# One value slab split in the preparation instead of in the first item, and one VectorE operation moved ahead of another

### What is the reference?

```python
ln_out = _ln(hidden_states, ln_w, ln_b)
q = _ln(_fp8_linear_pertensor(ln_out, wq, ...).reshape(b, s, g, hpg, d), qln_w, qln_b)
k = _ln(_fp8_linear_pertensor(ln_out, wk, ...).reshape(b, s, g, d), kln_w, kln_b)
v = _fp8_linear_pertensor(ln_out, wv, ...).reshape(b, s, g, d)
core = _gqa(q, k, v).reshape(b, s, nh * d)
qx = _ln(_fp8_linear_pertensor(ln_out, wqx, ...).reshape(b, s, g, hpg, d), qxln_w, qxln_b)
kx, vx = jnp.split(jnp.einsum('bsi,oi->bso', cond, w_kv_x), 2, axis=-1)
kx = _ln(kx.reshape(b, sc, g, d), kxln_w, kxln_b)
xout = _gqa(qx, kx, vx.reshape(b, sc, g, d)).reshape(b, s, nh * d)
catq = _div_clamp_fp8(jnp.concatenate([core, xout], axis=-1), proj_smooth)
return jnp.einsum('bsi,oi->bso', catq, wproj) * (proj_in_scale * proj_w_scale)
```

### What was edited?

The heads of slab 15 are formed on ScalarE in the preparation, between the rounding of the second token half's copies and the second context value heads, and its tails on GpSimd right ahead of item 0. Apart from that, VectorE forms the first context value tails ahead of the sums of item 1 and no longer behind them.

```diff
@@ ScalarE, item
-                if i == 0:
-                    straight_heads(15)
                 if i in QUANT_ITEMS:
                     inputs_out(*QUANT_ITEMS[i])
                 quantise_in(i)
@@ ScalarE, preparation
             context_value_heads(0)
             ln_out(1)
+            straight_heads(15)
             context_value_heads(1)
             w_evacuate(12)
@@ VectorE, preparation
             w_tail(11)
+            context_value_tails(0)
             sums(1)
             dve.wait_ge(s["pow_done"], 1)
             add_eps(1)
-            context_value_tails(0)
             context_value_tails(1)
@@ GpSimd, item
                 if project_next:
                     power(i + 2)
-                if i == 0:
-                    straight_tails(15)
                 if i == 2:
                     key_heads(1)
@@ GpSimd, preparation
             key_heads(0)
             key_tails(0)
+            straight_tails(15)
             item(0, 0)
```

### Where does the old version spend its time?

One profiled execution on the slowest core, in us unless ns is written; L12 is line 12 of the kernel. 1 busy time (PEld: TensorE's weight loads), 2 busy tenths in 40 slices (PEclk: granted clock), 3 DMA queues, 4 the chain that ended last, 5 costly groups with the idle time before them and its releaser, 6 DMA issues.

```text
span 527.8 us, 12520 instructions
## 1 busy us (share of the span) xinstructions
PE 482.5 (91%) x4278; PEld 386.4 (73%) x4285; DVE 437.5 (83%) x998; ACT 390.1 (74%) x1090; POOL 324.9 (62%) x372
## 2 busy tenths in 40 slices
PE   5878886999999999999999999999999885999993
PEld 5567665887888888888888888888877753567753
DVE  4759766999998999899988999989999888966633
ACT  3748566999988888888787887788887855666640
POOL 0507448789776766667666677667775610877750
PEclk9969997999999999999999999999999999999998
DMA  8526294111120000000000000001012221534226
GB/s 271 166 78 195 92 219 141 42 42 41 44 79 1 2 1 2 1 2 2 1 1 2 2 1 2 2 1 42 2 42 91 70 82 41 189 88 104 83 69 212
DMA packets 16448, 33.61 MB, mean 64 GB/s; under 512 B 2845, under 2 KB 9505, under 8 KB 16386
## 3 DMA queue, kind: packets, MB, share of 16 engines
q1 hardware_dynamic: 14178, 27.69, 17.0%
q0 software_dynamic: 2208, 5.12, 3.4%
HBM read 25.46 MB, written 6.16 MB: 60 GB/s over the span
## 4 chain that ended last, share of the span: by engine, by line
PE 61%; DVE 14%; POOL 7%; DMA 6%; issue 6%; ACT 3%; SPq 3%; POOLq 0%; DVEq 0%; ACTq 0%
PE ps L392 48%; PE ps L491 6%; PE ps L542 4%; POOL sums L1882 3%; DMA ring<-in_wall 2%; PE ps L548 2%; SPq L351 2%; DVE wlo L1188 2%; DVE xn L1261 1%; DMA ring<-sums 1%; POOL rstd L1794 1%; DVE var L1252 1%; DMA ring<-in_wp 1%; DVE negmax L1285 1%; DMA phi<-rows,xn 1%
## 5 line engine op out<-in xcount | busy, mean ns | idle before, releaser
L1809 POOL TENSOR_SCALAR late<-late,rinv 128x256 f32<-128x256 f32 x128 | 71.2, 569 | 79.7 <-DVE rinv L1293 79.7
L392 PE MATMUL ps<-whi,xq 128*128 128x128 f16 (+1 forms) x512 | 93.5, 249 | 5.5 <-issue 4.7
L392 PE MATMUL ps<-wlo,xq 128*128 128x128 bf16 (+1 forms) x512 | 90.3, 250 | 0.0
L1800 POOL TENSOR_TENSOR qklo<-q,late 128x512 bf16<-128x512 f32 x64 | 74.6, 1166 | 11.5 <-DVE late L1273 11.5
L928 ACT ACTIVATE late<-ps,negmax 128x256 f32<-128x256 f32 x128 | 59.6, 472 | 27.1 <-DVE negmax L1285 26.7
L1794 POOL TENSOR_TENSOR rstd<-var,mhalf 128x10 f32<-128x10 f32 x32 | 63.1, 1971 | 17.3 <-DVE var L1256 17.3
L823 ACT ACTIVATE q<-ps,aff 128x512 f32<-128x512 f32 (+1 forms) x96 | 68.9, 720 | 1.5 <-PE ps L491 1.4
L392 PE MATMUL ps<-late,vuse 128*128 128x256 f32 x256 | 67.9, 392 | 0.9 <-ACT late L823 0.8
L392 PE MATMUL ps<-phi,catq 128*128 128x256 f16 (+1 forms) x272 | 64.3, 282 | 3.2 <-DVE plo L1218 1.6
L392 PE MATMUL ps<-plo,catq 128*128 128x256 bf16 (+1 forms) x262 | 61.0, 278 | 0.0
L392 PEld LDWEIGHTS ps<-whi,xq 128*128 128x128 f16 x512 | 50.9, 99 | 9.6 <-issue 4.9
(11 more groups left out here) (204 smaller groups left out, 1328.1 us busy)
## 6 DMA issues: line engine op xcount, KB each, us to landing
ring<-in_wall SPq DMA_DIRECT2D x16, 512.0 KB, 4.8
ring<-in_ffn SPq DMA_DIRECT2D x11, 512.0 KB, 3.6
ring<-in_wp SPq DMA_DIRECT2D x8, 512.0 KB, 3.8
ring<-sums SPq DMA_DIRECT2D x8, 256.0 KB, 4.7
rows<-stage SPq DMA_DIRECT2D x2, 768.0 KB
x_sb<-in_x SPq DMA_DIRECT2D x2, 512.0 KB, 7.2
vxhi<-phi SPq DMA_DIRECT2D x4, 256.0 KB, 5.6
vxlo<-plo SPq DMA_DIRECT2D x4, 256.0 KB, 5.5
```

Of the source, the lines that this page charges most:

```text
L392: return nc.tensor.matmul(o, lhsT, rhs, start=start, stop=stop, **k)
L1800: PL.tensor_tensor(qklo[:, cols], q32[:, cols], qk[:, cols], ALU.subtract).then_inc(s["qlo_done"], 1)
L1809: last = PL.tensor_scalar(prob[:, cols], prob[:, cols], rinv[:, n:n + 1], 1.0, ALU.mult, ALU.mult)
```

### How fast was the old version?

| | |
|---|---|
| device time of the profiled execution | 529.65 us |
| its span | 527.8 us |
| TensorE busy | 482.5 us (91%) |
| VectorE busy | 437.5 us (83%) |
| ScalarE busy | 390.1 us (74%) |
| GpSimd busy | 324.9 us (62%) |
| TensorE busy in 79 to 88 us, granted clock | 4.22 of 9 us, 0.82 |
| TensorE busy in 100 to 112 us, granted clock | 12.00 of 12 us, 1.00 |
| TensorE's longest wait in 66 to 108 us | 4.8 us, for GpSimd's query tails (line 1800) |

### What did the forecast say?

The prediction took GpSimd to set the pace where the change acts. Gains of 4.7 us in item 1 and 0.9 us in the preparation sum to 5.6 us, less 0.3, giving 523.2 us, range 520.8 to 525.8.

### Faster or slower?

The edit saved 1.3% of the run time.

The kernel after takes 522.67 us, the median of four runs (520.04 to 523.86), against 528.83 us for the kernel before on the same chip: a ratio of 0.987, with a 95% interval of 0.9839 to 0.9901. It is faster by 6.2 us.

What follows compares the result with a forecast made beforehand.

Steps and rivals of the forecast that it cites:

- GpSimd sets the pace of item 1: In attention item 1, GpSimd's work was taken to set the pace; item 1 carried 6.9 us too much.
- The tails as five microseconds in front of the query tails: In item 1, GpSimd's late slab tails, 81.05 to 86.06 us, precede the query tails, for which TensorE stands 4.8 us.
- Item 1 at 13.3 us, 4.7 us gained: Item 1 falls from 18.0 to about 13.3 us; its softmax starts some 2.2 us later behind the normalisation than item 2's.
- the 0.3 us taken off the sum: Allowance given back from the summed gain of 5.6 us.
- The preparation, 0.9 us: Second context value product starts 1.6 us earlier; its heads queue behind the moved slab heads on ScalarE, leaving about 0.9 us.
- The strongest way to a slower end: Slab lands after 57 us, holding up context value heads; GpSimd's tails slow VectorE; about 530.5 us; slower given 0.03.
- The shift carries through: Items after item 1 are dense on TensorE and should carry the gained time through.

### Why was the prediction right, and where its reason fell short?

**The main cause.** The gain comes from item 1 of the attention, which fell from 18.01 to 12.67 us, and there from when GpSimd could form the late slab's tails. Before, these tails had to wait for ScalarE's heads of the same slab, and the heads stood in ScalarE's list behind its split of a projection slab that only landed at 79.71 us, although the value slab itself had long been there. This is ScalarE's line for the heads before:

```profile
80.24 1.32 ACT L823 ACTIVATE whi<-ring,wscale 128x512 f16<-128x512 f32 x2
```

So GpSimd stood 3.94 us and then, at 81.05 us, began five microseconds of tails in front of the query tails that TensorE needed. With the heads formed in the preparation and the tails left in item 0, item 1 took 14.07 us; with those tails also held until the projection slab was split, as before, 18.50 us; with the tails free but ScalarE given 1.3 us of needless copies at the old place, 14.11 us. By these profiled executions 3.94 of the 5.34 us are the tails' early start, and the other 1.40 us are that they leave item 0 altogether.

These sizes stand on one execution each. The median times point the same way, but by less. With the tails left in item 0 the ratio to the kernel before was 0.9921 (0.9895 to 0.9948), and with them also held 0.994 (0.9916 to 0.9964): about 1 us apart and within noise, where item 1 of the two profiles differs by 4.43 us. The profiled execution of the held tails, 528.15 us, was the second slowest of ten, and what item 1 took in the others is not known. With the needless copies the ratio was 0.9891 (0.986 to 0.9923), which leaves no room for ScalarE's time on the heads as the main cause.

**GpSimd sets the pace of item 1: right.** After, TensorE's wait of 4.8 us for the query tails is gone. With TensorE's wait filled by needless matmuls and the tails left late, item 1 still took 17.59 us.

**The tails as five microseconds in front of the query tails: the step whose reason fell short.** The prediction put the excess of item 1 down to the place of this piece in GpSimd's list. It did not ask why the piece began only at 81.05 us, when GpSimd had been idle for 3.94 us; the releaser was ScalarE's heads of the slab. Begun without that wait, the same tails took 3.80 us (76.49 to 80.29), and left in item 0 they cost 1.40 of the 5.34 us. The forecast did not suffer from this, and that much of it is luck: the change takes away the wait and the tails alike, and the gain was reckoned from the lengths of items 1 and 2 and not from the tails.

**Item 1 at 13.3 us, 4.7 us gained: mis-sized, 12.67 us and 5.34 us.** ScalarE's softmax did start 2.27 us later behind the normalisation than in item 2 (79.83 - 75.37 against 90.23 - 88.04), as forecast with 2.2 us; but item 1 was only 1.69 us longer than item 2 (12.67 against 10.98). Part of the delay was made up right behind: ScalarE's squares followed the start of the softmax by 2.46 us in item 1 (82.29 - 79.83) and by 3.24 us in item 2 (93.47 - 90.23), where ScalarE stood 0.36 us for TensorE; in item 1 TensorE had done the projection of item 3 by then. These 0.6 us of item 1, and the 0.3 us taken off the sum, make up most of what the measured 6.2 us has over the 5.3 us forecast.

**The clock was left out of the sum, at little cost.** Before, TensorE's granted clock fell from 1.00 to 0.50, that is from 2.4 to 1.2 GHz, in the wait of 4.8 us, and the matmuls behind it ran at half speed until 91.5 us; after, it stayed at 1.00. This is the stretch before (PE busy, PEld, DVE, ACT, POOL, granted clock, DMA share, GB/s):

```profile
84.00:92.00 8.00, 4.55 (x33) 3.71 (x34) 4.99 (x9) 4.45 (x16) 7.92 (x11) 0.57 0.57 196
```

Held at 1.00 by the needless matmuls, the clock gave back 0.42 us of item 1, because TensorE then waited 0.25 and 1.01 us for GpSimd; the time of that kernel, 528.0 against 528.35 us, shows no gain clear of noise. The Trainium skill, "TensorE: Matmul & The Clock Gate", section Terms, puts the penalty at about the throttled time times the share of the clock that is lost; by that, an estimate from this row is 8 us x (1 - 0.57) = 3.4 us. The measurement decides: 0.42 us here, where another engine was the next limit.

**The preparation, 0.9 us: it held in the profiled execution, 0.95 us, and rests on a landing.** VectorE's order alone made the preparation 1.55 us shorter (ratio of the times 0.9974, 0.995 to 0.9997); with the slab's heads ahead of the context value heads on ScalarE, the gain depends on when the slab lands. In the four profiled executions that have both the slab's heads and VectorE's new order in the preparation, ScalarE's slab heads started 3.94, 4.15, 4.20 and 4.69 us behind the squares of item 1, and the preparation was 0.95, 0.74, 0.68 and 0.18 us shorter than before: each microsecond of later landing takes about one from the gain, and 0.95 us came with the earliest landing of the four. The times do not tell the whole change (0.987, 0.9839 to 0.9901) from the slab's move alone (0.9889, 0.985 to 0.9928).

**The strongest way to a slower end** asked for a slab that lands after 57 us and for VectorE slowed by GpSimd's tails. It did not come. The slab's heads started between 54.55 and 55.70 us in the five profiled executions that form them in the preparation, and beside the tails VectorE's context value tails took 0.68 us at 62.66 us, as without them. None of VectorE's operations there has both inputs in SBUF, so a slowing of such operations was not put to the test.

**The shift carries through: right.** From the squares of item 1 to the end of the attention the kernel after is 6.36 us shorter, against 6.29 us for the preparation and item 1 together; the 0.3 us by which the sum was cut were not lost.

### What carries over to other kernels?

Where an engine starts a costly piece late, read who released it before pricing the piece: here a short operation stood in another engine's list behind a wait for an unrelated transfer, and moving it gave 3.94 of 5.34 us in the profiled executions. Work whose data has long landed belongs ahead of waits for later transfers. And a gain that is put behind a transfer's landing, as in the preparation here, varies from execution to execution by as much as the landing does (0.18 to 0.95 us here).

### What did the runs show of the hardware?

VectorE's key tails (128x256, both inputs in SBUF) took 0.42 us when they started 0.08 us ahead of GpSimd's query tails and 1.42 us when GpSimd started 0.01 us ahead; GpSimd's operation took 1.36 us in the first case and 1.15 us in the second. The Trainium skill, "SBUF — State Buffer", section Who interferes with whom, says that the order of issue decides who blocks; the trace agrees.

TensorE's clock does not fall behind every wait of a given length: behind a wait of 1.61 us for the same context value tails it read 0.52 in 55 to 58 us in the profiled execution of the slab's move alone, and 1.00 in the kernel before. Both times the same eight matmuls stood right ahead of the wait (1.23 and 1.22 us for all eight); the runs do not show what made the difference.

The same load of 512 KB let ScalarE start its heads 4.0 us (50.59 to 54.55, after the whole change) or 5.3 us (50.24 to 55.58, with the slab's move alone) after its issue; both times ScalarE was waiting for the landing.
